# Attention worked in groups of three batches, with one block-diagonal value product and the division after it

## The diff under test

Batch 0 is a group by itself; the other 15 batches form five groups of three. The scores, the top-k and the exponentials are still made batch by batch. The masked exponentials of a group's batches are written side by side (`pm`), so that five transposes turn 114 columns at once. The values of a group lie in a block-diagonal tile `vS`: rows are batch and key, columns are batch, head, and 16 channels with a 17th column of ones in each block; zeros and ones come from the host once, and the values are brought in by three transfers for each group, in pieces of 16 numbers. One product per head (114 keys, 51 columns) then gives the results of the three batches and the sums of their weights. VectorE inverts those sums and multiplies the results by them while it takes them out of PSUM (`divide`), in place of ScalarE's copy, VectorE's sums and GpSimd's division. The loops are written out in full on every engine, and GpSimd masks the queries of batch n+2 ahead of the weights of batch n.

```diff
+def group_of(n):
+
+    return (n + GB - 1) // GB, (n - 1) % GB if n else 0
+
+
+def members(g):
+
+    return range(GB * g - GB + 1, GB * g + 1) if g else range(1)
 
...
@@ -444,6 +458,7 @@
             for e in range(EARLY):
                 load_w(e, e)
             sp.wait_ge(f2_mm, NT)
+            sp.dma_start(vS[0:GB * T], a["vblank"].rearrange("p (b h c) -> p b h c", b=GB, h=NH)).then_inc(v_blank, 16)
             for e in range(EARLY, RING):
...
@@ -452,14 +467,13 @@
             sp.wait_ge(v_out, 16 * NT)
             v_img = v_dram[0:NTOK].rearrange("(t b) c -> b t c", b=B)
 
-            def load_v(n, s):
-
-                if past(n, 2):
-                    sp.wait_ge(pv_mm, n - 1)
-                sp.dma_start(vS[0:T, s], v_img[n]).then_inc(v_loaded[s], 16)
-
-            pipeline(sp, [(load_v, 0)], B, 2, 2)
-
+            sp.wait_ge(v_blank, 16)
+            for g in range(NG):
+                if g >= 1:
+                    sp.wait_ge(pv_mm, g)
+                for b, n in enumerate(members(g)):
+                    sp.dma_start(vS[b * T:(b + 1) * T, b, :, 0:HD], v_img[n].rearrange("t (h c) -> t h c", h=NH))\
+                      .then_inc(v_loaded, 16)
 
             sp.wait_ge(ctl_ready, 1)
             more = sp.value_load(ctl[0:1, NE + XTRA:NE + XTRA + 1], min_val=0, max_val=XTRA // RING)
...
@@ -765,41 +782,52 @@
                                  start=(i == 0), stop=(i == len(parts) - 1))
                 ins.then_inc(sc_mm, 1)
 
-            def turn_probs(n, s):
-                pe.wait_ge(pn_ready, n + 1)
-                if past(n, 2):
-                    pe.wait_ge(pt_ready, n - 1)
+            def turn_probs(g):
+                w = len(members(g)) * T
+                pe.wait_ge(pm_ready, GB * g + 1)
+                if g >= 2:
+                    pe.wait_ge(ot_ready, g - 1)
                 for tile in range(5):
-                    ins = nc.tensor.transpose(ps(2 + 2 * s, tile * P, (tile + 1) * P, T), pm[:, s, tile], ident[:])
+                    ins = nc.tensor.transpose(ps(2 + 2 * (g % 2), tile * P, (tile + 1) * P, w),
+                                              pm[:, g % 2, tile, 0:w], ident[:])
                 ins.then_inc(pt_mm, 1)
 
-            def values(n, s):
-                pe.wait_ge(pt_ready, n + 1)
-                pe.wait_ge(v_loaded[s], (n - s) * 8 + 16)
-                if past(n, 2):
-                    pe.wait_ge(ot_ready, n - 1)
+            def values(g):
+                m = len(members(g))
+                pe.wait_ge(pt_ready, g + 1)
+                pe.wait_ge(v_loaded, 16 * (GB * g + 1))
+                if g >= 1:
+                    pe.wait_ge(pv_ready, g)
                 for hh in range(NH):
-                    ins = mm(ps(6 + s, hh * HD, (hh + 1) * HD, T), ptS[0:T, s, hh * T:(hh + 1) * T],
-                             vS[0:T, s, hh * HD:(hh + 1) * HD], start=True, stop=True)
+                    at = (hh % 8) * m * (HD + 1)
+                    ins = mm(ps(6 + hh // 8, at, at + m * (HD + 1), T), ptS[0:m * T, g % 2, hh * T:(hh + 1) * T],
+                             vS[0:m * T, 0:m, hh], start=True, stop=True)
                 ins.then_inc(pv_mm, 1)
 
-            def turn_out(n, s):
-                pe.wait_ge(pv_ready, n + 1)
+            def turn_out(g):
+                m = len(members(g))
+                pe.wait_ge(pv_ready, g + 1)
                 for k in range(KD):
-                    ins = nc.tensor.transpose(ps(6 + s, 256 + k * T, 256 + (k + 1) * T),
-                                              oS[0:T, s, k * P:(k + 1) * P], ident[0:T, 0:T])
+                    for b in range(m):
+                        at = P + (k * m + b) * T
+                        ins = nc.tensor.transpose(ps(3 + 2 * (g % 2), at, at + T),
+                                                  oS[0:T, b, k * P:(k + 1) * P], ident[0:T, 0:T])
                 ins.then_inc(ot_mm, 1)
 
 
-
-            for k in range(B + 4):
-                for fn, lag in ((scores, 0), (turn_probs, 2), (values, 3), (turn_out, 4)):
-                    if 0 <= k - lag < B:
-                        fn(k - lag, (k - lag) % 2)
-                if k == 1:
-                    project_v()
-
-            pe.wait_ge(ot_ready, B)
+            scores(0)
+            scores(1)
+            project_v()
+            scores(2)
+            for g in range(NG):
+                turn_probs(g)
+                scores(GB * g + 3)
+                values(g)
+                scores(GB * g + 4)
+                scores(GB * g + 5)
+                turn_out(g)
+
+            pe.wait_ge(ot_ready, NG)
             for j in range(NT):
                 if j >= 2:
                     pe.wait_ge(h_ready, 3 * NT + j - 1)
...
@@ -1048,49 +1076,55 @@
+            def exps(n):
+                s = n % 2
                 act.wait_ge(nb_ready, n + 1)
-                if past(n, 2):
+                if n >= 2:
                     act.wait_ge(pm_ready, n - 1)
...
                 for tile in range(5):
                     ins = fn(ex[:, s, tile], scS[:, s, tile], ACT.Exp, scale=0.25,
                              bias=nb[:, s, tile:tile + 1])
                 ins.then_inc(exp_ready, 1)
-                if isinstance(n, int) and n == 0:
+
+            def copy_probs(g):
+                act.wait_ge(pt_mm, g + 1)
+                if g >= 2:
+                    act.wait_ge(pv_mm, g - 1)
+                w = len(members(g)) * T
+                fn(ptS[0:w, g % 2], psum[0:w, (2 + 2 * (g % 2)) * 512:(2 + 2 * (g % 2)) * 512 + NTOK], ACT.Copy)\
+                    .then_inc(pt_ready, 1)
+
+            def copy_oT(g):
+                act.wait_ge(ot_mm, g + 1)
+                m, first = len(members(g)), members(g)[0]
+                for k in range(KD):
+                    at = P + k * m * T
+                    ins = fn(xnT[:, k, B:B + NTOK].rearrange("p (t b) -> p t b", b=B)[:, :, first:first + m],
+                             ps(3 + 2 * (g % 2), at, at + m * T).rearrange("p (b t) -> p t b", b=m), ACT.Copy)
+                ins.then_inc(ot_ready, 1)
+
+            for n in range(B):
+                copy_scores(n)
+                if n % GB == 2:
+                    if n >= GB:
+                        copy_oT(n // GB - 1)
+                    copy_probs(n // GB)
+                exps(n)
+                if n == 0:
                     for j in range(NT):
                         act.wait_ge(v_mm, j + 1)
                         fn(g_tok[:, j], ps(6 + j % 2, 0, D), ACT.Copy).then_inc(v_ready, 1)
-
...
@@ -1398,29 +1432,39 @@
 
                 v.memset(cell[:, 0:1], 0.0)
 
-            def keep_mask(n, s):
+            def keep_mask(n):
+                s = n % 2
+                if n >= 2:
+                    dve.wait_ge(pm_ready, n - 1)
                 v.tensor_tensor(keep[:, s], scS[:, s], cthr[:, s].unsqueeze(2).broadcast_to([P, 5, T]), ALU.is_ge)\
                     .then_inc(keep_ready, 1)
 
-            def sum_probs(n, s):
-                dve.wait_ge(pm_ready, n + 1)
-                v.tensor_reduce(rinv[:, s], pm[:, s], X, ALU.add).then_inc(sum_ready, 1)
-
-            def invert_sums(n, s):
-                dve.wait_ge(sum_ready, n + 1)
-                v.reciprocal(rinv[:, s], rinv[:, s]).then_inc(rinv_ready, 1)
-
-            def topk(n, s):
-
-
+            def divide(g):
+                m, first = len(members(g)), members(g)[0]
+                dve.wait_ge(pv_mm, g + 1)
+                if g >= 1:
+                    dve.wait_ge(ot_mm, g)
+                o = psum[0:T, 6 * 512:8 * 512].rearrange("p (a x) -> p a x", a=2)[:, :, 0:8 * m * (HD + 1)]
+                o = o.rearrange("p a (x c) -> p a x c", c=HD + 1)
+                v.reciprocal(rinv[0:T, :, 0:8 * m], o[:, :, :, HD]).then_inc(rinv_ready, 1)
+                dve.wait_ge(rinv_ready, g + 1)
+                for u in range(2):
+                    ins = v.tensor_tensor(
+                        oS[0:T, 0:m, u * P:(u + 1) * P].rearrange("p b (h c) -> p h b c", h=8),
+                        o[:, u, :, 0:HD].rearrange("p (h b) c -> p h b c", h=8),
+                        rinv[0:T, u, 0:8 * m].rearrange("p (h b) -> p h b", h=8).unsqueeze(3)
+                        .broadcast_to([T, 8, m, HD]), ALU.mult)
+                ins.then_inc(pv_ready, 1)
+
...
-            pipeline(dve, [(topk, 0)], B, 2, 2)
+            for n in range(B):
+                topk(n)
+                if n % GB == 0 and n:
+                    divide(n // GB - 1)
             dve.wait_ge(top_step, 6 * B)
-            keep_mask(B - 1, 1)
-            sum_probs(B - 1, 1)
-            invert_sums(B - 1, 1)
+            keep_mask(B - 1)
+            divide(NG - 1)
...
-            def mask_p(n, s):
+            def mask_p(n):
+                s = n % 2
+                group, b = group_of(n)
                 pool.wait_ge(exp_ready, n + 1)
                 pool.wait_ge(keep_ready, n + 1)
-                if past(n, 2):
-                    pool.wait_ge(pt_mm, n - 1)
```

(104 more changed lines are left out.)

## The computation

```python
q = (x @ Wq.T).reshape(B, S, H, D).transpose(0, 2, 1, 3)   # k, v the same way
scores = einsum('bhqd,bhkd->bhqk', q, k) / sqrt(D)
kth = top_k(scores, S // 2)[0][..., -1:]
thr = clip(adaptive_threshold, 0.0, 1.0)
keep = (scores >= kth) & (scores >= thr)
attn = softmax(where(keep, scores, -inf), axis=-1)
out = einsum('bhqk,bhkd->bhqd', attn, v)
return out.transpose(0, 2, 1, 3).reshape(B, S, H * D) @ Wo.T + bo
```

## The kernel as it stood

| what | before |
| --- | --- |
| median of 3 runs | 595.32 us |
| the profiled execution | 593.29 us, span 591.5 us |
| TensorE busy in the whole span | 498.7 us (84%) |
| VectorE busy in the whole span | 334.8 us (57%) |
| mean granted clock of TensorE, whole span | 0.831 |
| window 350 to 420 us: busy of each 10 us | TensorE 10.00; VectorE 6.41 to 8.16 |
| window 350 to 420 us: granted clock of TensorE | 0.50 |
| first scores product of the attention | 321.77 us |
| last top-k ends, last mask of kept scores begins | 423.64 us |
| first matmul of the output projection | 434.34 us |
| VectorE: reduction L1407, reciprocal L1411 | 352 ns, 190 ns each, 16 of each |
| ScalarE: copy of turned probabilities L1075, 38x608 | 656 ns each |

### Profiler output for the unedited kernel

One profiled execution on the slowest core, in us unless ns is written; L12 is line 12 of the kernel. 1 busy time (PEld: TensorE's weight loads), 2 busy tenths in 40 slices (PEclk: granted clock), 3 DMA queues, 4 the chain that ended last, 5 costly groups with the idle time before them and its releaser, 6 DMA issues. The chain is left out here.

```text
span 591.5 us, 8401 instructions
## 1 busy us (share of the span) xinstructions
PE 498.7 (84%) x2718; PEld 363.1 (61%) x2718; DVE 334.8 (57%) x1224; ACT 132.7 (22%) x379; POOL 187.1 (32%) x199
## 2 busy tenths in 40 slices
PE   4972976949859992699979699999998999999996
PEld 3651444626435562444766498898865659988885
DVE  0389898998969876955481677767513240000002
ACT  1122020200201112243213334434421311111110
POOL 0214675666656749300121233333201030000003
PEclk9986997989979996789998755555555789999999
DMA  9905603012030000830038100000000020169843
GB/s 268 395 5 124 218 14 106 2 54 71 1 109 20 1 18 14 291 137 0 0 119 308 51 7 5 6 9 6 9 1 0 1 67 12 35 225 313 283 135 98
DMA packets 36888, 52.34 MB, mean 88 GB/s; under 512 B 9441, under 2 KB 30379, under 8 KB 35860
## 3 DMA queue, kind: packets, MB, share of 16 engines
q1 hardware_dynamic: 36372, 50.55, 26.1%
q0 software_dynamic: 480, 1.31, 0.8%
HBM read 44.05 MB, written 9.90 MB: 91 GB/s over the span
## 5 line engine op out<-in xcount | busy, mean ns | idle before, releaser
L499 PE MATMUL psum<-r 128*128 128x80 f32 (+2 forms) x432 | 69.9, 319 | 0.9 <-ACT r L1035 0.7
L1580 POOL TENSOR_TENSOR sr<-r 128x512 f32<-128x512 f32 x38 | 48.7, 1283 | 62.9 <-DVE r L1270 62.9
L621 PE MATMUL psum<-r,ident 128*128 128x512 f32 x76 | 44.6, 671 | 28.0 <-DVE r L1258 27.7
L499 PEld LDWEIGHTS psum<-r 128*128 128x128 f32 (+1 forms) x432 | 57.0, 182 | 8.4 <-ACT r L1035 1.1
L1521 DVE TENSOR_TENSOR r<-r,psum 128x320 f32<-128x320 f32 x16 | 7.8, 487 | 79.2 <-ACT r L1127 79.2
L617 PE MATMUL psum<-r,ident 128*128 128x512 f32 x76 | 44.4, 668 | 9.7 <-POOL r L1568 9.7
L763 PE MATMUL psum<-r 128*128 128x38 f32 x192 | 41.2, 394 | 6.5 <-POOL r L1635 5.7
L632 PEld LDWEIGHTS psum<-sr,ident 128*128 128x128 f32 x320 | 40.3, 192 | 8.8 <-issue 7.7
L763 PEld LDWEIGHTS psum<-r 128*128 128x128 f32 x192 | 39.0, 308 | 8.2 <-POOL r L1635 6.4
L632 PE MATMUL psum<-sr,ident 128*128 128x128 f32 (+1 forms) x320 | 42.2, 277 | 0.5 <-POOL sr L1580 0.5
L1568 POOL TENSOR_TENSOR r<-r 128x512 f32<-128x512 f32 x38 | 40.9, 1077 | 2.9 <-DMA r<-r 2.9
(11 more groups left out here) (238 smaller groups left out, 903.3 us busy)
## 6 DMA issues: line engine op xcount, KB each, us to landing
r<-in_gate_up SPq DMA_DIRECT2D x8, 1024.0 KB, 6.2
r<-in_down SPq DMA_DIRECT2D x12, 512.0 KB, 8.4
packed_dram<-r SPq DMA_DIRECT2D x4, 768.0 KB, 3.2
r<-packed_dram SPq DMA_DIRECT2D x3, 768.0 KB, 5.0
xs_dram<-in_zero SPq DMA_DIRECT2D x16, 128.0 KB, 2.6
w1t<-in_gate_up SPq DMA_DIRECT2D x2, 1024.0 KB, 5.6
sr<-in_down SPq DMA_DIRECT2D x4, 512.0 KB, 7.8
w2t<-in_gate_up SPq DMA_DIRECT2D x2, 1024.0 KB, 7.1
```

The costliest lines, as they stand in the source:

```text
L499: ins = mm(dst, lhs(k), rhs(k), start=(k == 0), stop=(k == chunks - 1))
L621: mm(ps(x_bank(t), 0, ST), ident[:], decayed[t % 2], start=False, stop=True).then_inc(x_mm, 1)
L1580: g.tensor_tensor(dst, s4(state[t % 2]), along_i(tcol(t, PR)), ALU.mult).then_inc(sr_ready, 1)
```

## A guess before measuring

TensorE was taken to bound the attention loop; 19.1 us per three batches would become about 14.6, VectorE then binding. With a tail of about 12 us the projection starts some 17 us earlier: 578 us, range 571 to 586.

## Measured

Change in run time: -3.6%.

The changed kernel takes 573.12 us (median of four runs, 571.87 to 574.27); the kernel before, measured beside it, takes 594.70 us. The ratio is 0.9641, with a 95% interval of 0.9606 to 0.9677: 21.6 us less.

A forecast was written before the change was run, and what follows sets the result against it.

The forecast's parts named there:

- The predicted distance: Attention loop: about 14.6 us per group of three batches, 4.85 a batch, with TensorE and VectorE nearly level.
- The steady loop: Attention loop's steady part: TensorE busy throughout, 6.38 us a batch before; about 14.6 us per group after.
- the bound passing to VectorE: Attention loop: VectorE, at 14.4 us per group, becomes the bound in place of TensorE, at 14.2.
- VectorE's step: VectorE in the loop: loses sum and reciprocal, some 0.4 us of 4.7 per batch; gains a 1.45 us division per group.
- the prediction's own sums: Work per group of three batches: 14.2 us for TensorE, from 19.1, and 14.4 us for VectorE.
- The products: TensorE's value products and turned results: 32 product records for 96, 51 columns for 16, 3.8 us per group for 6.6.
- the five transposes: TensorE in the loop: one set of transposes for three batches, about 1.5 us in place of 3.6.
- The tail: Last top-k to output projection: a serial chain for three batches at once, about 12 us, where it was 10.7.
- the 17 us: Output projection: starts some 17 us earlier, and TensorE carries that to the end.
- The end of the top-k steps and divisions: End of the attention loop on VectorE: near 405 to 407 us, where it was 423.64.
- The way to the other side: Group's three value transfers in 64-byte pieces: at 5.5 us each, five groups held up 5.8 us each, ending near 607 us.

## Looking back

### Why the prediction was right, and where it fell short

**The main cause.** TensorE bounded the attention loop of the kernel before: three batches took 19.12 us and it was busy in all of them. The change makes one set of products and one of transposes for three batches, which leaves 13.18 us of TensorE work; the loop falls to 14.60 us per group, and VectorE, with 13.79 us of work, now sets the pace. With TensorE's products alone reduced to a quarter in the old kernel (4 of 64 columns for 16 of 16) and GpSimd masking the queries first, and every sum, division and copy of the old kernel kept, it took 574.4 us, nearly the 573.1 of the change. With the change's products put back to their old number, groups stood 16.23 us apart with TensorE full, and the time was 584.3 us. With VectorE's sums put back into the changed kernel, the distance rose to 15.55 us and the time to 577.4.

**That lighter work was needed but not enough.** The prediction named TensorE's work and VectorE's, and never the order in which GpSimd masks the queries of batch n+2 and the weights of batch n, though the change turned it round. With the weights first, a circle closes from batch to batch: TensorE's scores of batch n+2 wait for its queries, the queries for GpSimd's weights of batch n, these for VectorE's mask of kept scores, and this for ScalarE's copy of the scores of batch n+1. In the steady loop of the kernel before TensorE was slower (6.38 us a batch) than the circle (5.7 us a batch, once the products were fewer), and the order was free: the new order alone gave 595.9 us for 594.5. Only the start of that loop shows the circle, as TensorE's waits before the scores of the third and fourth batch:

```profile
334.68 1.53 PE L763 MATMUL psum<-r 128*128 128x38 f32 x12 [2.98 <-POOL r L1635]
...
339.53 2.78 PE L763 MATMUL psum<-r 128*128 128x38 f32 x12 [2.74 <-POOL r L1635]
```

Once TensorE was lighter the order was worth half of the gain: the changed kernel with the old order took 583.8 us, with groups 16.65 us apart. In the old kernel with a quarter of the products the attention took 102.5 us in the old order and 94.5 in the new (585.9 and 574.4 us in all, where a part of the difference lies behind the attention). The predicted distance came out because its sum silently took the queries to be ready, which was luck: the same sum would have given 578 us for the changed kernel with the old order too, which took 583.8.

**The steady loop: right in what bounds it, with errors that cancel.** Predicted were about 14.6 us per group and the bound passing to VectorE; measured are 14.60 us and a division of 1.5 us (predicted 1.45). VectorE's step, which was to lose 0.4 us of 4.7 without the sum and the inverse, lost 0.2: its masks stand 4.45 us apart. And the prediction's own sums were 14.2 us for TensorE and 14.4 for VectorE; the 14.6 that it went on with stands above both without a term for it.

**The products: too dear.** They were estimated at 3.8 us per group and took 2.87, and the five transposes took 1.17 us for an estimated 1.5, so TensorE has 13.2 us of work and not 14.2: the two engines are less level than was said, and TensorE has 1.4 us to spare in a group.

**The tail: mis-sized.** From the last top-k to the projection the prediction counted a serial chain of about 12 us for three batches at once, longer than the 10.7 before. The chain is there as described, but takes 9.1 us from the last mask on; the products in it are 2.9 us. This is 2.9 of the 3.5 us between the 17 us that the projection was to start earlier and the 20.5 that it did, and so most of the difference between the predicted 578 us and the measured 573.1, which the range of 571 to 586 holds. The end of the top-k steps and divisions came at 404.7 us, just ahead of the predicted 405 to 407.

**The way to the other side did not come.** It had the three value transfers of a group, in pieces of 64 bytes, late for the next products. They need 8.0 us from the end of the products that free the tile to the next products, as two runs showed in which the last group's products had to wait for them (the products put back, and GpSimd's old order put back), and the loop leaves 11.7 us, 9.9 before the last group; only the very first products waited, 1.6 us. It was the right thing to fear: with the products put back, the last group did wait 3.3 us for values beyond the copy it needs anyway.

**Not the loops.** Writing out the loops alone gave 595.4 us, no difference.

**What stays open.** The run that put products and transposes back to their old number took 577 to 593 us with the granted clock moving, so the full undoing of TensorE's saving was shown in a distance (18.36 us per group at a clock of 0.50) and not in a time. Of the last 1.0 us of the gain, behind the attention, the trace shows the place, TensorE's waits for the rows of the experts, 0.9 us for 1.9, but not why they are shorter.

### What to carry to other kernels

Count the work of the engine that is full over one turn of the loop, and look at once for the next bound: here it was another engine's work, and beside it a circle through a third engine's fixed order, which the old profile showed only in two waits at the start of the loop. When a change does two things, run each alone and both together; here one alone did nothing, the other alone gave half, and only together did they give the whole. A wider product over several batches can cost much less than its columns suggest: here 16 products of 51 columns took 2.87 us, and 16 of 16 columns 2.24.

### What the runs showed of the hardware

In the kernel before, TensorE's granted clock was 1.00 (2.4 GHz) from 331.7 to 336.8 us, where the engine paused for 2.98 us and then worked for 2.10; it paused again for 2.75 us, and the clock was 0.50 (1.2 GHz) from 336.8 us on. It stayed at 0.50 through the steady loop although the engine was busy in 19.12 of 19.12 us, and in 83.99 of the 84.50 us from 345.5 to 430. The Trainium skill, "TensorE: Matmul & The Clock Gate", Part 1, has half rate as the state of an idle engine and full rate as that of a busy one. This trace differs, and it decides: here TensorE ran almost without a pause at half the clock. In the run with the transposes made three times one group had a mean granted clock of 0.61, right after one of 18.36 us in which the engine was busy throughout at 0.50, and the same 96 products took 4.86 us there for 6.58 at 0.50; its executions spread from 577.4 to 593.1 us at mean clocks of 0.855 to 0.817 over the span. Whether the added transposes raised the clock or chance did was not tried; the kernel before, too, varied from 592.4 to 604.3 us beside these runs. Work that is added for an experiment is a poor yardstick where the clock can move.

A transfer of 38 KB in 608 pieces of 64 bytes was issued in 0.23 to 0.27 us when the queue had been idle, as one in 38 pieces was; the second and third of three in a row kept the queue 2.1 to 2.3 us each. In the kernel before, where two in 38 pieces followed each other directly, the second took 0.29. The Trainium skill, "DMA: Bandwidth & Descriptors", section "Bandwidth", says beside its figures for transfers issued from GpSimd that those under 64 KB are descriptor-dominated. These were issued from SyncE, and the trace agrees: the packets of one transfer in 38 pieces were moved in 0.9 us (346.7 to 347.6), and those of three in 608 pieces each in 6.7 us (398.9 to 405.7), 2.2 us for the same bytes.
